# Expert blocks of a fused MoE: both up products in one PSUM bank, four blocks in flight

## The edit

W1 and w3 results of block k go into the two halves of bank k % 4, which one semaphore reports, after the last of the four matmuls. An up block waits for the product (on DVE) of block k-4, the silu waits for both up products and has four buffers, in another tile. Downs and pieces come four blocks behind the ups instead of three.

```diff
-LAG = 3
+LAG = 4
+UPS = 4
-        act_h = buf_g[:, NHB * CT:(NHB + 2) * CT].rearrange("p (b n) -> p b n", b=2)
+        act_h = buf_1[:, CHUNK * NE * C:CHUNK * NE * C + UPS * CT].rearrange("p (b n) -> p b n", b=UPS)
 # PE, up(k)
-                for bank, hi, lo, done, free in ((0, w1_h, w1_l, e1_summed, silu_ready),
-                                                 (2, w3_h, w3_l, e3_summed, hh_ready)):
-                    if k >= 2:
-                        pe.wait_ge(free, k - 1)
-                    o = ps[0:rows, bank + k % 2, 0:CT]
-                    part = slice(b * P, b * P + rows)
-                    tokens = f_r[:, c * CT:(c + 1) * CT]
+                if k >= UPS:
+                    pe.wait_ge(hh_ready, k - UPS + 1)
+                part = slice(b * P, b * P + rows)
+                tokens = f_r[:, c * CT:(c + 1) * CT]
+                for n, (hi, lo) in enumerate(((w1_h, w1_l), (w3_h, w3_l))):
+                    o = ps[0:rows, k % UPS, n * CT:(n + 1) * CT]
                     pe.matmul(o, hi[:, part], tokens, start=True, stop=False)
-                    pe.matmul(o, lo[:, part], tokens, start=False, stop=True).then_inc(done, 1)
+                    mm = pe.matmul(o, lo[:, part], tokens, start=False, stop=True)
+                mm.then_inc(e_summed, 1)
 # ACT, silu(k)
-                act.wait_ge(e1_summed, k + 1)
-                if k >= 2:
-                    act.wait_ge(hh_ready, k - 1)
-                act.activation(act_h[0:rows, k % 2, :], ps[0:rows, k % 2, 0:CT], ACT.Silu).then_inc(silu_ready, 1)
+                act.wait_ge(e_summed, k + 1)
+                act.activation(act_h[0:rows, k % UPS, :], ps[0:rows, k % UPS, 0:CT], ACT.Silu).then_inc(silu_ready, 1)
 # DVE, hidden(k)
                 dve.wait_ge(silu_ready, k + 1)
-                dve.wait_ge(e3_summed, k + 1)
-                dve.tensor_tensor(hh[0:rows, b, :], act_h[0:rows, k % 2, :], ps[0:rows, 2 + k % 2, 0:CT],
+                dve.tensor_tensor(hh[0:rows, b, :], act_h[0:rows, k % UPS, :], ps[0:rows, k % UPS, CT:2 * CT],
                                   ALU.mult).then_inc(hh_ready, 1)
```

More of the change, by code:

```diff
@@ L364, in program @@
         resid_ready = sem("resid_ready")
-        e1_summed, e3_summed, silu_ready, hh_ready, eo_summed, eo_gated, out_ready, stored = (
-            sem("e1_summed"), sem("e3_summed"), sem("silu_ready"), sem("hh_ready"),
+        e_summed, silu_ready, hh_ready, eo_summed, eo_gated, out_ready, stored = (
+            sem("e_summed"), sem("silu_ready"), sem("hh_ready"),
             sem("eo_summed"), sem("eo_gated"), sem("out_ready"), sem("stored"))
```

## The computation

```python
for e in range(NE):                                   # NE = 8, hidden 170 each
    hh = jax.nn.silu(flat @ w1[e].T) * (flat @ w3[e].T)
    out = out + weights[:, e:e + 1] * (hh @ w2[e].T)
return x + out
```

## Where the time went without the edit

| what | before |
|---|---|
| time, median of 3 runs (lowest to highest) | 911.72 us (910.86 to 912.46) |
| the profiled execution: its time, its span | 910.44 us, 908.3 us |
| busy in the span: PE, DVE, ACT, POOL | 843.7, 676.4, 580.3, 465.7 us |
| PE busy in 780 to 880 us, by 20 us | 12.27, 16.39, 18.16, 17.35, 14.81 us |
| granted clock there (1.00 is full) | 0.87, 0.88, 0.83, 1.00, 1.00 |
| PE busy in 880 to 900 us, granted clock | 19.52 us, 0.83 |

### One profiled run, no edit

How to read it: one execution, slowest core, us unless ns; L and a number is a source line. 1 busy time by engine, 2 the same in 40 slices (tenths; PEclk the granted TensorE clock), 3 DMA queues, 4 the chain that set the end, 5 groups by cost and what they waited for, 6 DMA issues and landing times.

```text
span 908.3 us, 17403 instructions
## 1 busy us (share of the span) xinstructions
PE 843.7 (93%) x6592; PEld 789.1 (87%) x6592; DVE 676.4 (74%) x1165; ACT 580.3 (64%) x947; POOL 465.7 (51%) x669
## 2 busy tenths in 40 slices
PE   4999999999999999999999999999988997778877
PEld 2999999989899999998989899999987986667777
DVE  5678777888886876977897877879778775653553
ACT  1676666676767667767766677776765765443532
POOL 3355555558665655566555655656545551322232
PEclk8999999999999999999999999999999999978988
DMA  3300100000100100000000100100100000000000
GB/s 121 111 11 21 21 10 11 21 18 5 22 18 5 23 16 7 22 16 8 22 10 13 22 11 13 22 10 14 22 1 22 6 8 1 4 4 4 4 4 9
DMA packets 25279, 16.21 MB, mean 18 GB/s; under 512 B 22274, under 2 KB 23924, under 8 KB 24954
## 3 DMA queue, kind: packets, MB, share of 16 engines
q1 hardware_dynamic: 25210, 15.29, 6.7%
HBM read 11.91 MB, written 3.38 MB: 17 GB/s over the span
## 4 chain that ended last, share of the span: by engine, by line
PE 74%; DVE 16%; ACT 4%; issue 2%; POOL 2%; DMA 1%; SPq 0%; DVEq 0%; POOLq 0%; ACTq 0%
PE ps L462 35%; PE ps L448 7%; PE ps L471 6%; PE ps L473 6%; PE ps L472 6%; DVE buf_r L1244 3%; PE ps L817 2%; DVE buf L1262 2%; PE ps L801 2%; DVE buf L1249 2%; PE ps L802 1%; PE ps L602 1%; PE ps L437 1%; DVE buf_g L1582 1%; PE ps L633 1%
## 5 line engine op out<-in xcount | busy, mean ns | idle before, releaser
L1062 POOL TENSOR_TENSOR buf<-buf,mean_a 128x300 f32<-128x300 f32 x510 | 384.6, 783 | 318.7 <-ACT buf L863 308.7
L462 PE MATMUL ps<-gcn_sb,buf 113*128 113x150 f32 x2736 | 391.5, 295 | 11.7 <-DVE buf_r L1244 10.7
L462 PEld LDWEIGHTS ps<-gcn_sb,buf 113*128 113x128 f32 x2736 | 361.0, 190 | 14.5 <-DVE buf_r L1244 12.9
L853 ACT ACTIVATE buf_r<-ps 128x450 fp32r<-128x450 f32 x342 | 186.8, 548 | 125.2 <-PE ps L462 125.0
L1244 DVE TENSOR_TENSOR buf_r<-ps,buf_r 128x450 fp32r<-128x450 f32 x342 | 209.6, 623 | 52.0 <-ACT buf_r L853 50.6
L863 ACT ACTIVATE buf<-ps,c,bn_t 128x900 f32<-128x900 f32 x171 | 188.4, 1102 | 89.1 <-PE ps L473 86.7
L1262 DVE TENSOR_REDUCE buf<-buf 128x12 f32<-128x900 f32 (+1 forms) x171 | 184.7, 1080 | 3.6 <-POOL buf L1062 3.5
L1249 DVE TENSOR_SCALAR buf<-ps 113x512 f32<-113x512 f32 x171 | 117.8, 689 | 91.8 <-PE ps L448 90.5
L471 PE MATMUL ps<-buf_r,w1g_h 128*128 128x450 f32 x342 | 142.7, 417 | 4.0 <-ACT buf L863 4.0
L473 PE MATMUL ps<-buf_r,w1g_l 128*128 128x450 f32 x342 | 125.4, 367 | 0.0
L472 PE MATMUL ps<-buf_r,w1g_h 128*128 128x450 f32 x342 | 125.1, 366 | 0.0
(11 more groups left out here) (179 smaller groups left out, 694.7 us busy)
## 6 DMA issues: line engine op xcount, KB each, us to landing
gx_rows<-gx_parts SPq DMA_DIRECT2D x22, 126.6 KB, 3.8
buf_g<-gx_rows SPq DMA_DIRECT2D x43, 63.3 KB
moe_sb<-moe SPq DMA_DIRECT2D x1, 2064.0 KB, 10.7
x_tile<-x SPq DMA_DIRECT2D x22, 84.4 KB, 3.6
buf_g<-gx_rows SPq DMA_DIRECT2D x43, 42.2 KB
tail_sb<-tail SPq DMA_DIRECT2D x1, 1269.5 KB, 6.2
buf_g<-gx_rows SPq DMA_DIRECT2D x43, 21.1 KB
gcn_sb<-gcn SPq DMA_DIRECT2D x1, 586.0 KB, 3.8
```

The costliest lines, as they stand in the source:

```text
L462: mm = pe.matmul(g_ps[:, v, at:at + 2 * V], h1[:, par, b, :], g("mix", BR)[:, b % 2 * 2 * V:(b % 2 + 1) * 2 * V], start=(k == 0), stop=(k ...
L853: act.activation(gh[:, par, v * HALF:(v + 1) * HALF], g_ps[:, v, :], ACT.Copy).then_inc(g_high, 1)
L1062: a = pool.tensor_tensor(split(h2w[:, par, :], SF)[:, cols, :], split(h2[:, par, :], SF)[:, cols, :], mean_a[:].rearrange("p (a v) -> p a ...
```

## On the chip

New time over old: 1.006, so slower.

The kernel after takes 918.64 us (median of 8 runs, 915.11 to 920.62), the kernel before beside it 912.33 us (910.78 to 914.82). The ratio is 1.006, with a 95% interval of 1.0037 to 1.0083: slower, by about 6 us. The profiled execution took 919.54 us, its span is 917.7 us, and its mean granted clock 0.968 (before: 0.977). The profile of the kernel before is of one of its fastest executions (span 908.3 us, where the recorded ones go from 908.2 to 916.5 us), so the two profiles lie further apart, 9.4 us, than the medians, 6.3 us. The busy time of the engines off PE is what it was: DVE 676.2 us, ACT 579.6, POOL 465.1.

The account below looks back on a forecast made before the run. The change was taken to act only in the last 154 us, the expert stage, where PE stops behind ACT and DVE work in program order. 911.7 - 8.5 (waits removed) + 2.5 (later silu) = 905.7 us, range 900 to 911.5.

Parts of the forecast that it names:

- this term: Expert stage: silu starts behind fourth up matmul, about 0.23 us later, at ten to twelve chain steps; 2.5 us added.
- The gain: Expert stage, before the first up matmul: four blocks in flight remove 8.5 us of PE's 21.4 us of stops.
- PE arrives sooner at a piece that waits for the same DVE: Expert stage: where PE gets ahead, it sooner meets a last-group piece waiting for the same ACT or DVE; no separate size.
- the lag moves all engines alike and costs nothing: Expert stage: longer lag moves pieces and blocks alike, changing no engine order but for one up block; no time added.
- The way to a slower time that the prediction named: Expert stage: last group's pieces set the pace, nothing is recovered, only the later silu remains; 914 us, chance of slower 0.12.

## Looking back

### Why the prediction was wrong

**The main cause** is that with both products in one bank the silu starts behind the fourth up matmul instead of the second, median 0.76 us after the block's first matmul instead of 0.52. With this later silu alone, in the kernel before, the time went to 922.8 us, 0.87% up (0.52 to 1.21%); the whole change is 0.60% up. The change keeps ACT and PE off one bank at the same time. The Trainium skill, PSUM — Partial Sum Buffer, section "PSUM bank collisions raise a hardware error", says that two engines must not access one bank in the same 32 partitions at once, reads and disjoint bytes included; no run here shows what would happen.

**The prediction had this term, and sized it at 2.5 us**: ten to twelve silus in the chain of waits, 0.23 us each. That is the first step that failed: the later silu alone cost about 8 us (922.8 against 914.5 us beside it). For full clock the term was about right. From the start of one piece of the last group to that of the next, nine steps at full clock are longer by 0.22 to 0.25 us in the change than before, 2.1 us in all; with the longer lag alone the same steps are within 0.02 us of those before. By program order every piece on DVE stands behind a product, every product behind its silu, so the delay is paid again and again. Two things were left out of the term. At the lower clock the two further up matmuls that the silu now waits for take nearly twice as long: in the change two of them start 0.43 us apart at 802.7 us, 0.24 us apart at 792.8 us, and the first step behind 802 us grew by 0.42 us. And the clock itself was lower: the median over all executions of the mean granted clock was 0.973 in the kernel before, 0.968 with the later silu alone and 0.9685 in the change. In the profiles three steps that ran at full clock before, and at least in part at the lower clock in the change, grew by 1.3 to 2.2 us each, 5.0 us in all; with 72 matmuls whose results nobody reads put into the two longest gaps of the change, the clock stayed full there, and they were between 0.02 us shorter and 0.24 us longer than before.

**The gain was sized at 8.5 us of 21.4 us of waits in front of the up blocks**, and that is the second step that failed. The 21.4 us count the stops twice, once for the matmuls (8.2 us) and once for their weight loads (13.2 us), so the ceiling was 8 to 13 us. The waits there did fall, to 1.9 us by the matmuls. What it brought was about 5 us: with the later silu in both, going from two blocks ahead to four lowered the ratio from 1.0087 to 1.0033 with a lag of three, and from 1.0115 to 1.0060 with a lag of four. Each pair alone is hardly clear of the noise; both agree. The rest went where the prediction had put some of it: PE arrives sooner at a piece that waits for the same DVE. PE's waits in the expert stage add up to 25.9 us before and 31.2 us after; the one ahead of a turn (a transpose on PE) that DVE's norm releases grew from 2.4 to 6.4 us, while the step of the chain that ends with it took 11.7 us in both.

**The clock was not in the sum at all.** Its weight is seen within one and the same kernel: the spans of the kernel before go from 908.2 us at a mean clock of 0.977 to 916.5 us at 0.965. In the profiled execution of the change the clock was at its lower level for 27.3 us of the stretch from 795 to 845 us, before for 16.8 us. With those 72 matmuls the clock stayed full from 800 to 840 us, and the time fell by 6.5 us to 912.1 us, level with the kernel before.

**That the lag moves all engines alike and costs nothing** was right for the kernel before: alone it gave a ratio of 0.9996 (0.9974 to 1.0019). Beside the later silu a lag of four reads 0.27 per cent higher than one of three, with two blocks ahead and with four. These intervals overlap, so it stays open; but 8 us of price less 5 us of gain leave 3 us, and the change lost 6.

**The way to a slower time that the prediction named**, 914 us if the pieces set the pace and only the later silu remains, was the right path and too cheap for the silu: the pieces' chain did set the pace, and the waits taken from the up blocks hardly shortened it.

How the 8 us of the later silu divide into longer chain and lower clock can be read roughly from executions with the same mean clock. At 0.968 the spans are 914.7 and 914.9 us in the kernel before, 919.6 us with the later silu alone, and 917.7 and 918.4 us in the change. So about 5 of the 8 us, and about 3 of the 6 us that the change lost, stand at an equal clock; the rest goes with the lower clock. The kernel with the later silu alone differs in nothing else, and its mean clock was 0.965 to 0.971 in six executions, that of the kernel before beside it 0.965 to 0.978. So its lower clock most likely follows from the later silu; in the change itself that is only argued.

### What to carry to other kernels

When two results are put into one PSUM bank to gain depth, the first reader starts behind the last writer: look whether that reader stands in a serial chain before counting what the depth gives. Count each stop once: a sum over a line can hold the same stop for the matmul and for its weight load. A wait that sits in front of the bound engine's next block isn't a gain in itself; ask what that engine meets next, and whether the same slow engine holds that too. Price each added step also at the lower clock, and look where the idle time of PE ends up: here 6.5 us hung on the clock behind two gaps.

### What was not expected of the hardware

In all profiles of this study the granted clock has two levels, 1.00 and 0.50 of 2.4 GHz. The Trainium skill, TensorE: Matmul & The Clock Gate, Part 1 on the clock gate, has these two, too; the trace agrees. What surprised is how long the lower level lasts behind nearly equal gaps: behind a wait of 2.76 us ahead of the same turn (at 821.2 us) it was 6.8 us in the kernel before, behind 2.75 us (at 822.9 us) 13.6 us with the longer lag alone, and PE was busy nearly all that time. A single profile therefore can't carry a difference of some microseconds; many executions, compared at the same mean clock, can.

Work that nobody needs can be free or better: 48 matmuls, 6.0 us of PE time, ahead of a turn that waited 6.4 us for DVE, and 24 ahead of the next long wait, took 6.5 us off the kernel after.
